# Unread half-precision products ahead of the decay and stabiliser products of an attention kernel

**Trace summary.** One profiled execution on the slowest core, in us unless ns is written; L12 is line 12 of the kernel. 1 busy time (PEld: TensorE's weight loads), 2 busy tenths in 40 slices (PEclk: granted clock), 3 DMA queues, 4 the chain that ended last, 5 costly groups with the idle time before them and its releaser, 6 DMA issues.

```text
span 525.9 us, 8725 instructions
## 1 busy us (share of the span) xinstructions
PE 400.9 (76%) x3051; PEld 296.3 (56%) x3051; DVE 408.0 (78%) x859; ACT 254.1 (48%) x309; POOL 140.7 (27%) x123
## 2 busy tenths in 40 slices
PE   0798969998989998934999997989860000399997
PEld 0677868887778887933444443434320000188886
DVE  3299676789795886654799998999999999865462
ACT  1351425266372643246643444999995443263400
POOL 2331293769775576662000000000001000000000
PEclk9857586769596887575899999999995555599999
DMA  7910102020202001011000000000000000223452
GB/s 224 348 59 2 41 3 81 0 82 2 80 2 82 22 22 42 0 41 41 0 1 0 0 0 1 1 0 0 0 0 1 0 0 0 80 73 104 144 155 86
DMA packets 27440, 23.90 MB, mean 45 GB/s; under 512 B 904, under 2 KB 27144, under 8 KB 27408
## 3 DMA queue, kind: packets, MB, share of 16 engines
q1 hardware_dynamic: 27408, 23.49, 14.3%
HBM read 15.10 MB, written 8.39 MB: 45 GB/s over the span
## 4 chain that ended last, share of the span: by engine, by line
issue 18%; PE 16%; DVE 12%; ACT 7%; POOL 3%; DVEq 1%; ACTq 0%; POOLq 0%
PE psum L1020 12%; DVE arena L1373 4%; PE psum L989 2%; ACT arena L647 2%; DVE arena L1464 2%; ACT arena L696 2%; ACT arena L686 2%; DVE arena L1452 1%; DVE arena L1372 1%; PE psum L977 1%; DVE arena L1458 1%; POOL arena L430 1%; POOL arena L443 0%; DVE arena L1407 0%; ACT arena L596 0%
## 5 line engine op out<-in xcount | busy, mean ns | idle before, releaser
L989 PE MATMUL psum<-arena 128*128 x576 | 125.9, 379 | 8.7 <-ACT arena L647 7.0
L989 PEld LDWEIGHTS psum<-arena 128*128 128x128 f16 x576 | 56.3, 98 | 78.1 <-issue 12.6
L647 ACT ACTIVATE arena<-psum 128x1024 f32 (+1 forms) x48 | 48.8, 1017 | 34.8 <-PE psum L989 34.8
L1020 PE MATMUL psum<-arena 128*128 128x256 f16 x576 | 63.2, 273 | 0.2 <-DVE arena L1541 0.2
L977 PE MATMUL psum<-arena 128*128 128x512 f16 x26 | 9.3, 532 | 67.5 <-DVE arena L1519 65.7
L1020 PEld LDWEIGHTS psum<-arena 128*128 128x128 f16 x576 | 56.2, 98 | 7.4 <-DVE arena L1541 0.5
L484 POOL PARTITION_ALL_REDUCE arena<-arena x4 | 2.4, 610 | 209.9 <-DVE arena L1488 75.4
L918 PE MATMUL psum<-arena 128*128 128x65 f32 x256 | 47.0, 343 | 0.5 <-DVE arena L1225 0.4
L918 PEld LDWEIGHTS psum<-arena 128*128 128x128 f32 x256 | 43.4, 256 | 2.0 <-issue 1.0
L977 PEld LDWEIGHTS psum<-arena 128*128 128x128 f16 x26 | 3.2, 129 | 73.4 <-DVE arena L1519 66.2
L717 ACT ACTIVATE arena<-arena 128x1536 int16 x16 | 24.1, 1565 | 23.4 <-DVE arena L1511 17.6
(11 more groups left out here) (195 smaller groups left out, 819.3 us busy)
## 6 DMA issues: line engine op xcount, KB each, us to landing
arena<-in_x SPq DMA_DIRECT2D x8, 512.0 KB, 8.1
arena<-in_ctx SPq DMA_DIRECT2D x16, 256.0 KB, 3.9
h_rows<-arena SPq DMA_DIRECT2D x8, 512.0 KB, 2.9
arena<-h_rows SPq DMA_DIRECT2D x8, 512.0 KB, 4.5
out_y<-arena SPq DMA_DIRECT2D x7, 512.0 KB, 3.2
arena<-in_L_ffn_w_gate SPq DMA_DIRECT2D x1, 768.0 KB, 8.8
arena<-in_L_ffn_w_up SPq DMA_DIRECT2D x1, 768.0 KB, 10.3
arena<-in_L_ffn_w_down SPq DMA_DIRECT2D x1, 768.0 KB, 9.0
```

The costliest lines, as they stand in the source:

```text
L647: nc.scalar.activation(gu[:, tb, t * TW:(t + 1) * TW], psum[:, 2 * t:2 * t + 2, :].rearrange("p a b -> p (a b)"), ACT.Copy).then_inc(s[don ...
L989: last = nc.tensor.matmul(psum[:, m, :], wT[:, wp, k, m * P:(m + 1) * P], xs[:, xp, k, ds(tb * S, S)], start=n == 0, stop=n == 3 * KH - 1)
L1020: last = nc.tensor.matmul(ps, os_[:, 2 * p + op, t * S + c * P:t * S + (c + 1) * P], wdT[:, wp, t, :], start=n == 0, stop=n == 3 * FT - 1)
```

**Old kernel.**

| | before |
|---|---|
| median of 3 runs | 527.81 us |
| the profiled execution's own time | 527.65 us |
| its span in the profile | 525.9 us |
| PE busy | 400.9 us (76%) |
| DVE (VectorE) busy | 408.0 us (78%) |
| ACT (ScalarE) busy | 254.1 us (48%) |
| POOL (GpSimd) busy | 140.7 us (27%) |
| granted TensorE clock, mean of the span | 0.805 |
| granted clock, 60 to 100, 100 to 140, 140 to 180, 180 to 220 us | 0.75, 0.72, 0.77, 0.74 |
| PE busy in these four stretches of 40 us | 35.01, 37.25, 37.14, 37.38 us |

**Task.**

```python
log_f = log_sigmoid(fg)
pcs = pad(cumsum(log_f))
log_D = where(ltr, pcs[1:, None] - pcs[None, 1:], -inf) + ig[None, :]
max_log_D = max(log_D, axis=-1, keepdims=True)
D = exp(log_D - max_log_D)
C = (q @ k.T) / sqrt(dh) * D
normalizer = maximum(abs(C.sum(-1, keepdims=True)), exp(-max_log_D))
h = (C / (normalizer + eps)) @ v
```

**Patch.** A helper issues six products of a 128 x 128 half-precision identity with 256 half-precision columns (the ones, read as half words) into PSUM. It is called in each row at three places: after the waits of `m_nat`, into the half of bank G that `m_nat` does not write, and after the waits of each of the two `diff` calls, into the first 256 columns of bank X0, which `diff` then writes. Nothing reads what the six products leave.

```diff
+            def fill_array(to):
+
+                for _ in range(6):
+                    nc.tensor.matmul(to, ident16, ones.bitcast(F16), start=True, stop=True)
+
             def a_tr(r):
...
             def m_nat(r):
                 pe.wait_ge(s["am_ready"], r + 1)
                 pe.wait_ge(s["em_ready"], r + 1)
+                fill_array(psum[:, G, 2 * P:4 * P])
                 for c in range(NC):
...
                     wait(pe, "prob_ready", 2 * r)
                 else:
                     pe.wait_ge(s["dec_exp"], 2 * r + 1)
+                fill_array(psum[:, X0, 0:2 * P])
                 for c in range(NC):
```

**Estimate beforehand.** The prediction took PE, paced by its clock, as the bound of attention rows: 3.4 us saved less about 2 us cost gives 1.4 us a row, 11 us in all, hence 516 us, 80% range 499 to 547 us.

**Effect.** Slower: a run takes 1.2% more time than it did.

The changed kernel takes 534.58 us (median of 4 runs, 534.18 to 544.21) beside 527.95 us before (4 runs): a ratio of 1.0123, 95% interval 1.0103 to 1.0143. It is slower by 6.6 us. Ratios here leave disturbed runs out on either side, so that they need not equal the quotient of two medians. The profiled execution took 534.29 us, its span is 532.6 us.

A forecast was written before the change was run, and what follows sets the result against it.

The forecast's parts named there:

- the rival named for that side: Six products too few to move the clock: 2.6 us added in each of eight rows, 549 us; slower had 0.35.
- That PE and its clock set the pace of a row: In an attention row of about 25.2 us, PE is the bound; about 13.5 us of it run at half speed.
- VectorE, which was feared to take part of a gain back: VectorE, busy some 19 us of a row, would take back part of 43 us if the low-clock stretch went entirely.
- The price, put at about 2 us a row: Two groups behind their waits cost 1.3 us a row at full clock, 2.6 at half; about 2 us taken.
- That the first group is free: The first group of six, ahead of 2.15 us of PE idle time before the stabiliser products, costs nothing.
- That the clock comes back about 7 us sooner in each row: The clock still falls in most rows, but dense columns restore it about 7 us sooner, saving 3.4 us a row.

**Why the prediction was wrong in its direction.**

The main cause: the 144 unread products add 16.5 us of work at the full clock to PE, which sets the pace of attention, and the clock gives back only 11.0 us. Between the first decay products and the feed-forward layer, PE's work at the full clock grew from 134.7 to 151.2 us, its busy time at half speed fell from 114.8 to 92.8 us, and the stretch grew from 223.25 to 227.92 us. Of the 6.7 us between these two executions attention has 4.7; the rest (a first row that starts 0.7 us later, and 1.2 us more in the 14 unread products that both kernels issue ahead of the feed-forward layer) did not come again in a second execution of the changed kernel, where attention alone was 8.1 us longer. Run again, beside 19 runs of before, the changed kernel took 533.1 us and before 528.7 (ratio 1.0086, interval 1.0045 to 1.0127), so that the loss stands; by the mean clock of all these runs it had 24.6 us less at the lower level, worth 12.3 us against 16.5 us of work.

The 534.6 us lie within the stated 499 to 547, and slower had been given 0.35; but the rival named for that side, products that do not move the clock at all, is not what happened.

- *That PE and its clock set the pace of a row: right.* PE's idle time hardly moved (31.1 to 30.3 us), and added work and regained clock make up the difference in the stretch to 0.1 us. VectorE, which was feared to take part of a gain back, did not hold PE up more than before: idle time did not grow. (With the products ahead of the stabilisers alone it did grow, to 36.8 us, mostly in waits for ScalarE.)
- *The price, put at about 2 us a row or 16 us in all, for two groups at a clock between the two levels: too low.* That 16 is near the 16.5 us of work is chance, since 16.5 us is three groups at the full clock. At the clock that they met, the three groups took about 22.0 us, 2.75 us a row: 16.5, and half of the 11.0 us that they ran at half speed (the windows of the new products alone). The case of no regained clock had been put at 549 us; with the same products over two rows of the array in place of 128, which bring no clock, the kernel took 549.7 us, but by three groups that cost and not by two, so that the match is partly luck.
- *That the first group is free, ahead of 2.15 us of idle time: wrong, and the reason that the price was too low by 6 us (22.0 for 16).* The wait had been read from two rows that follow each other. In the trace of before it is there in two rows of eight, as the waits of PE over the stretch say (us in total, times, longest):

```profile
PE psum L848 <- DVE arena L1163: 4.3, 2, 2.1
```

  After the change one is left, and PE's idle time in the stretch fell by 0.8 us only. In the other rows PE had work ahead of the stabilisers without a pause, and each product was paid for:

```profile
PE psum L840 <- DVE arena L1170: 1.5, 1, 1.5
```

- *That the clock comes back about 7 us sooner in each row: this is the step that failed.* It was to save 3.4 us a row, some 27 us in eight rows. The kernel's own products were busy at half speed for 114.8 us before and 81.8 after (92.8 less the 11.0 of the new products), which saves 16.5 us, 2.1 us a row. With the price of 22.0 us and the 0.8 us of idle time this is the same 4.7 us: 22.0 - 16.5 - 0.8. So of the miss of some 16 us between the 11 us forecast and the 4.7 us lost in attention, about 11 lie in this term and 6 in the group called free. The mechanism was right: products over all 128 rows lift the clock, and over two rows they don't (141.0 us at half speed in the slowest of four runs; over all four 6.9 us more at the lower level than before). Its size was guessed from one row, without a row of the trace that showed what six products do.
- *Why so little came of eighteen products a row.* The three places are not alike. Six ahead of the first decay products alone, which met the full clock, or the most part of it, in six rows of eight, left 92.1 us at half speed and a kernel of 525.1 us beside 529.5 (ratio 0.995, interval 0.9876 to 1.0024). Six ahead of the second decay products alone came, in seven rows of eight, after the clock had fallen; they ran at half speed themselves, left 116.8 us there, and made the kernel slower (532.9 us beside 528.7, ratio 1.0066, interval 1.0025 to 1.0107). All three together brought no more clock in their traces than the first place alone (92.8 us, and 96.5 in another run), and hardly more over all runs (24.6 us less at the lower level than before, beside 20.5), at three times the work.
- *How many it takes.* With twelve at each place, 34.2 us of work were added (134.7 to 168.9), and half-speed time fell by 78.5 us to 36.3, worth 39.2: 524.7 us beside 529.5, without a proven difference (ratio 1.0006, interval 0.9942 to 1.0069). So the second six of each group earned more than the first six: 28.2 us of clock (92.8 - 36.3, halved) for 17.7 us of work, where the first earned 11.0 for 16.5. In this kernel six is a number that pays and does not hold the clock.

The Trainium skill, in "TensorE: Matmul & The Clock Gate", section "What's actually happening", says that the throttled state is the default and that the clock follows how busy PE has been recently. The trace agrees that more of the right work lifts the clock (0.71 to 0.76 in the mean of the stretch), but not that being busy is enough: before, PE was busy without a pause from 132.7 us to past 144 us and stayed at 1.2 GHz, and the two-row products kept it busy and lifted nothing (0.68, in the slowest of their four runs). Two of the microseconds of before, of 11 alike from 133 to 144 us (columns as in the windows above):

```profile
134.00:135.00 1.00, 1.00 (x6) 1.00 (x7) 1.00 (x6) 0.00 (x0) 1.00 (x1) 0.50 0.00 0
...
143.00:144.00 1.00, 1.00 (x16) 0.76 (x16) 0.25 (x1) 0.00 (x0) 1.00 (x1) 0.50 0.00 0
```

What stays open: which of the first two places is the better one (the stabilisers alone gave 529.2 us beside 529.5, interval 0.9902 to 1.0318), whether more products in the first place alone would be faster than before, and whether it is the rows of the array in use or the non-zero entries in them that lift the clock. Traces of single executions carry the half-speed times, and executions of one kernel differ: the granted clock of the runs with the first place alone lay between 0.806 and 0.839 in ten runs, that of the changed kernel between 0.808 and 0.835 in ten.

**What to carry to other kernels.**

Price unread products on a busy PE at their full time, and set against it what a trace shows of regained clock: added work, against half of the time at the lower level that vanishes. In this kernel they were worth most ahead of the fall of the clock and not behind it, with all rows of the array. Measure each place alone, since gains of several places need not add up while their costs do, and take the clock of many runs beside that of one trace. Before calling a group free because of an idle time behind it, count in how many rows that idle time is there.

**What was not expected of the hardware.**

The clock can fall while PE is busy without a break: at 142 us of the run after, 1.00 busy in each microsecond, it went from 1.00 to 0.50 and was back 3 us later. Products of the same columns left 180.7 us at the lower level (median of ten runs) over 128 rows of the array and 214.8 us (median of four, on another chip) over two, where before has 205.3 and 207.9 on these chips. And one kernel can differ by 12 us between executions with nothing changed: the 19 runs of before on one chip took 521.46 us (mean clock 0.819) to 533.67 us (0.798), where the first 4 runs lay between 527.6 and 528.3 us.
